# Rows of segments two and three sent beside the first segment's units, those of the last segment beside the second one's

### What is the reference?

```python
def _L2(x, ...):                      # mixture of experts, 4096 tokens
    s = sigmoid(concat([x, t]) @ W_router.T)
    _, topk_idx = top_k(s + router_bias, 2)
    gates_full = ...                  # two of eight experts per token
    for e in range(8):
        h = gelu(x @ r_w1[e].T)
        routed_out += h @ r_w2[e].T * gates_full[:, e:e + 1]
    return (shared_out + routed_out) / 4

def _L3(h, z, ...):                   # recurrence over the 64 steps, on the output of _L2
    gate = sigmoid(h @ Wh.T + z_t @ Wz.T + b)
    h = tanh(h * (1 - alpha) + gate * z_t)
```

### What does the change do?

`sends_at` says at which slots a row group is loaded and sent; SyncE's and GpSimd's programs both ask it. Before, groups 8 to 31 (segments two, three and four) go out at every second slot from 0 to 46. After, groups 8 to 23 go out at the same slots as before (0 to 30), nothing is sent at slots 32 to 46, and groups 24 to 31, those of the last segment, go out at every second slot from 80 to 94, in the last third of the second segment's units. Nothing else is changed.

```diff
         def sends_at(slot):
 
-            g = NGS + slot // 2
-            return [g] if slot >= 0 and slot % 2 == 0 and g < NG else []
+
+            early = [NGS + slot // 2] if slot % 2 == 0 and 0 <= slot < 4 * NGS else []
+            q = slot - SLOTS - 32
+            return early + ([3 * NGS + q // 2] if q % 2 == 0 and 0 <= q < 2 * NGS else [])
```

### What did one profiled run look like?

How to read it: one execution, slowest core, us unless ns; L and a number is a source line. 1 busy time by engine, 2 the same in 40 slices (tenths; PEclk the granted TensorE clock), 3 DMA queues, 4 the chain that set the end, 5 groups by cost and what they waited for, 6 DMA issues and landing times. The chain is left out here.

```text
span 855.9 us, 15026 instructions
## 1 busy us (share of the span) xinstructions
PE 760.4 (89%) x5216; PEld 668.1 (78%) x5216; DVE 599.5 (70%) x1111; ACT 414.9 (48%) x835; POOL 334.5 (39%) x379
## 2 busy tenths in 40 slices
PE   6788487999999999999998998987998998999897
PEld 6755266778787887878786877986997998899675
DVE  2388938978878798887889753544875785677274
ACT  2388524555564655556472323442554555455143
POOL 2223204433232343424244165775533442462462
PEclk9999868999999999989999999997999999999899
DMA  9960097000000000000000226884334343532211
GB/s 367 409 269 1 0 331 258 1 26 1 1 25 0 25 1 25 1 1 26 0 27 12 87 102 199 287 267 132 124 120 148 108 127 118 149 124 85 77 57 44
DMA packets 64248, 89.05 MB, mean 104 GB/s; under 512 B 5552, under 2 KB 53552, under 8 KB 64176
## 3 DMA queue, kind: packets, MB, share of 16 engines
q1 hardware_dynamic: 57744, 71.13, 24.2%
q0 software_dynamic: 6144, 16.79, 6.1%
q10 hardware_dynamic: 288, 0.17, 0.1%
HBM read 47.18 MB, written 40.89 MB: 103 GB/s over the span
## 5 line engine op out<-in xcount | busy, mean ns | idle before, releaser
L1353 PE MATMUL PS<-xh,w13h 128*128 128x512 f32 x256 | 105.2, 411 | 3.1 <-DVE xl L1107 3.1
L1354 PE MATMUL PS<-xl,w13h 128*128 128x512 f32 x256 | 103.9, 406 | 0.0
L1355 PE MATMUL PS<-xh,w13l 128*128 128x512 f32 x256 | 103.0, 402 | 0.0
L687 POOL TENSOR_TENSOR cnd<-cnd,gates 128x512 f32<-128x512 f32 x16 | 22.9, 1428 | 194.4 <-ACT cnd L850 194.4
L869 ACT ACTIVATE hh<-hbuf 128x512 fp32r<-128x512 f32 x64 | 40.2, 629 | 91.6 <-DVE hbuf L1119 85.0
L737 POOL DMA_INDIRECT sorted_x<-ring,slot_of x64 | 63.7, 995 | 52.1 <-DVE slot_of L1188 23.9
L752 POOL DMA_INDIRECT picked<-sorted_y,slot_by_step x64 | 63.0, 984 | 29.0 <-issue 26.5
L1649 PEld LDWEIGHTS PS<-hid,whT 128*128 128x128 f32 x512 | 62.1, 191 | 15.5 <-ACT hid L934 15.5
L770 POOL TENSOR_TENSOR o<-z,hid 128x128 f32<-128x128 f32 x64 | 32.4, 506 | 106.8 <-ACT hid L934 106.6
L1649 PE MATMUL PS<-hid,whT 128*128 128x64 f32 x512 | 67.7, 275 | 6.1 <-ACT hid L934 6.0
L1219 DVE TENSOR_TENSOR bl<-PS,bh 128x512 fp32r<-128x512 f32 (+1 forms) x48 | 32.1, 669 | 57.5 <-ACT bh L899 57.5
(11 more groups left out here) (216 smaller groups left out, 2297.2 us busy)
## 6 DMA issues: line engine op xcount, KB each, us to landing
sorted_x<-zero SPq DMA_DIRECT2D x4, 2944.0 KB, 19.5
rows_in<-sorted_x SPq DMA_DIRECT2D x44, 256.0 KB, 3.2
sorted_y<-by SPq DMA_DIRECT2D x44, 256.0 KB, 2.5
w_raw<-in_wst_dram SPq DMA_DIRECT2D x10, 512.0 KB, 11.0
Xs<-in_xs_dram SPq DMA_DIRECT2D x8, 512.0 KB, 9.6
Tz<-in_tz_dram SPq DMA_DIRECT2D x8, 512.0 KB, 10.7
xT<-in_xt_dram SPq DMA_DIRECT2D x8, 512.0 KB, 11.0
x_rows<-rowbuf SPq DMA_DIRECT2D x16, 256.0 KB, 2.4
```

The lines of the kernel that those rows point to most:

```text
L1353: pe.matmul(o, wh, bh, start=first, stop=False, **kw)
L1354: pe.matmul(o, wh, bl, start=False, stop=False, **kw)
L1355: return pe.matmul(o, wl, bh, start=False, stop=last, **kw)
```

### What were the times without the change?

| | |
|---|---|
| time, median of 3 runs | 855.52 us (855.21 to 856.97) |
| the profiled execution, its own time | 857.65 us |
| its span in the profile | 855.9 us |
| mean granted TensorE clock | 0.951 of full speed |
| busy: TensorE / VectorE / ScalarE / GpSimd | 760.4 / 599.5 / 414.9 / 334.5 us |
| indirect sends `sorted_x<-ring` (GpSimd) | 64, median 963 ns, from 488.1 to 579.0 us; landing 3.3 us |
| indirect gathers `picked<-sorted_y` (GpSimd) | 64, median 958 ns, from 580.3 to 832.9 us; landing 2.8 us |
| loads `ring<-x_rows` (SyncE) | 32, landing 2.1 / 3.3 / 4.4 us (least, median, most) |
| stores `sorted_y<-by` (SyncE) | 48, landing 2.1 / 2.6 / 4.1 us |
| idle of VectorE until a gather has landed | 23.8 us in 9 places |

### What was expected?

GpSimd's queue of sends was taken to pace the first segment's routing and delay the first gather, stalling TensorE. Terms -5.7 - 3 - 1 + 3 = -6.7 us gave 849 us, range 844.5 to 855.

### What happened to the run time?

The kernel now needs 0.89% more time.

The changed kernel took 864.56 us (median of 4 runs, 862.47 to 865.53) beside 856.25 us of the kernel before (855.21 to 857.09): a ratio of 1.0089, with a 95% interval of 1.0065 to 1.0112. It is slower by about 8 us. The profiled execution of the changed kernel took 864.66 us, its span is 862.9 us, its mean granted clock 0.948 (0.951 before).

The account below looks back on a forecast made before the run.

Parts of the forecast that it names:

- TensorE's stall at the first boundary: Before the block after the first segment: TensorE's 6.39 us idle nearly goes as the mix starts 5.9 us sooner; 5.7 us won.
- its slow clock: Behind that stall TensorE ran at granted 0.50, then 0.82; this nearly goes, about 3 us of its work won.
- quieter DMA queues: From 560 to 580 us, with 16 indirect DMAs fewer in the first segment's queue; may give 1 us.
- The first gather: At the first segment's end: waits for the store instead of the sends, starting near 574.4 us instead of 580.27.
- 3 us lost in the second segment: Second segment's last four units: 20.2 us of sends return to GpSimd ahead of adds the recurrence needs; estimated 3 us lost.
- This first half: Second segment's last four units: a 2.5 us send barely fits GpSimd's idle time of about 2.8 us before each add.
- The second half: Second segment's last four units: the send's row, loaded late behind the store in SyncE's queue, lands in 3.3 us.
- The other side: Second segment: all 8 sends hold add, recurrence and TensorE about 2 us each; 16 us lost, 862 us; slower had 0.11.

### Why was the prediction wrong?

**The outcome and its cause.** The prediction was 849 us and faster; the kernel became slower, 864.56 us beside 856.25. The main cause is a loop over three engines in the second segment's last units, where the last segment's rows now go out. GpSimd's send stands ahead of its add of an output row; SyncE's output store waits for that add; the load of the next row stands behind that store in SyncE's queue; the next send waits for that load, and the next add for that send; and the recurrence's state waits for the add. One turn: add at 620.74 us, store 621.23, load 622.52, send 625.46, add 627.73, state 628.27 us. It took 7.0 us from add to add, where the same two adds lay 2.2 us apart before. From the first to the sixteenth add of the recurrence the time grew from 49.2 to 62.7 us, 13.5 us. With the rows loaded early and the same sends it was 51.8 us; with the late rows waited for and no sends 49.5 us; both together made the loss. The 2.6 us of the sends alone fell at the first of them, which stands behind two gathers and ahead of an add; the other 10.9 us are the loop's.

**The gain was right in kind and too large in size.** The prediction gave 5.7 us for TensorE's stall at the first boundary, 3 us for its slow clock and 1 us for quieter DMA queues, 9.7 us in all. With the last segment's sends left out and their loads early, so that only the shorter queue of the first segment was left, the kernel's ratio to the one before was 0.9943 (0.9921 to 0.9965): 4.9 us, or 3.0 to 6.8. The first gather did start when the prediction said, at 574.24 us against 574.4, with the store 0.6 us sooner than before and the gather 3.2 us behind it instead of 2.7. But the second gather, issued at 575.52 us, let the first mix start only at 579.31 us, 3.8 us later and not 2.7 as before the change (581.55 to 584.29 us); TensorE still stood 2.15 us; and even this shorter stall was followed by five microseconds at a granted clock of 0.66. Six kernels were traced with the shorter queue. TensorE stood 1.52 to 3.87 us in them; in four the clock fell in this way, in two it stayed full. From the first send to the recurrence's first add the four took 104.9 to 105.2 us, the two 102.3 and 103.1, and the kernel before 110.8. Taking the stall and its clock as gone altogether was too generous; the 1 us for quieter queues no run shows by itself.

**The step that failed: 3 us lost in the second segment.** The prediction put 2.5 us of send into 2.8 us of idle time ahead of each add, found that it fits barely, and counted the row's load, behind "the store" in SyncE's queue, as a landing of 3.3 us (of the loads alone the median is 3.4 us, from 2.1 to 4.1). The 2.8 us came from the two adds with the longest idle time (3.12 and 2.81 us); before the change GpSimd idled 0, 1.78, 3.12, 2.81, 1.44, 2.42, 2.50 and 1.74 us ahead of the eight adds that now have a send ahead of them, 15.8 us against 20.2 us of sends. This first half held all the same: with the rows there in time the sends cost about 3.2 us of the kernel's time (0.9980 against 0.9943, whose intervals just overlap), and the time from the first to the sixteenth add grew by 2.6 us, at the add that had no idle time ahead of it; from the eighth to the sixteenth add it was 24.3 us, and 24.2 before. The second half failed: it counted how long a load takes to land and not what the store ahead of it waits for. There are two kinds of store in that queue: that of a block's result, which waits for VectorE, and every eighth slot that of four output rows, which waits for GpSimd's add. Behind the first a load made GpSimd wait once, for 1.30 us; the second ties the load to the engine that waits for it, and the two waits behind it were 4.25 and 4.49 us. The term was 13.5 us instead of 3, 10.9 of them by this loop, and with 4.9 us won instead of 9.7 the sum changes its sign: -4.9 + 13.5 = +8.6 us, against 8.3 us between the medians.

**The other side was named, by its number more than its cause.** The prediction's strongest way to a slower kernel, every send holding its add by about 2 us, gave 862 us; slower had a chance of 0.11. It had the path right, from a held add to the recurrence to TensorE. But sends whose rows were there held a state only once, for 2.2 us. In the changed kernel the delay lay in a few places, four waits of a state for an add, 11.4 us in all, the longest 4.6, and most of it came from rows that were late, of which this way has nothing. That its number came near is luck. What would have raised the chance was in the program itself: following what SyncE's queue holds between two row loads in those slots, and what each of these entries waits for.

**What was not the cause.** DMA traffic: with the loads early, all the sends and all the bytes were there, and the ratio was 0.9980 (0.9959 to 1.0000); with loads and sends in the same slots as the change has them, and only the add put ahead of the send, it was 0.9983 (0.9961 to 1.0004). Late rows by themselves: GpSimd waited 11.4 us for rows in the kernel without sends and the ratio was 0.9944 (0.9918 to 0.9971), the same as without these waits. A late add is made up as long as it is ready before the next state needs it; a send of 2.5 us on top of the wait is what used that room up. How much of the 13.5 us is TensorE's slower clock and how much the waiting itself was not separated by a run; both follow from the same stalls (0.66 us busy in 642 to 646 us, then a granted clock of 0.53). An estimate: in the four windows of 4 us from 626 to 634 and from 646 to 654 us TensorE was busy for 1.42, 4.00, 3.08 and 4.00 us at a granted 0.90, 0.68, 0.53 and 0.62; at full clock this work would have taken 4.4 us less. With two of the row loads moved ahead of the output store the clock stayed full from 600 to 660 us, and 6.8 us were lost between the first and the sixteenth add by waiting alone.

**How the bars are read.** The send's bar on GpSimd is 0.96 us, while its data land 2.4 to 4.1 us after issue. The Trainium skill, page "Perfetto Trace Analysis", section "DMA Instruction — SWDGE (GPSIMD)", says that such a bar ends when the descriptors (the orders to the DMA engines) have been generated, not when the data have moved. The trace agrees in that a bar of 0.96 us is over before its data have landed, which is 2.4 us after issue at the earliest. It is this bar, and the 0.30 us behind it, that stands ahead of an add on GpSimd, and its length was nearly the same in the first segment and in the second (0.96 us in the median, and 0.96 to 1.00).

### What carries over to other kernels?

Before work is moved into an engine's idle time, read that idle time ahead of every step it is to go into, not at two of them, and follow each queue that feeds it in program order: a prefetch that stands behind a store which waits for the consumer's own result is no prefetch, and it turns two small delays into a loop. Two delays that are small alone (here 0.3 and 2.6 us between the first and the sixteenth add) can cost several times their sum once they share the same slack (13.5 us), so a change that adds both is tested with each left out. Where filler work shares an in-order engine with a step of a recurrence, try the step first in the slot and the filler behind it: here that gave back 9.3 of 13.5 us, and early loads 10.9. The two together were not run.

### What did the runs show of the hardware?

At the first boundary one stall of TensorE of 6.39 us (before the change) was followed by a granted clock of 0.50 and then 0.82 over ten microseconds. In six traces with the shorter queue of sends the stall there was 1.52 to 3.87 us: behind 2.15, 2.32, 2.68 and 3.87 us the granted clock was 0.66 over five microseconds, behind 1.52 and 2.35 us it stayed full. Shortening the stall gave back part of the slow clock in four of six executions and all of it in two, and its length alone does not tell which.
